# Graph layer with dense count matrices: counts built by halves of the source blocks, interleaved with the products

**Profile.** How to read it: one execution, slowest core, us unless ns; L and a number is a source line. 1 busy time by engine, 2 the same in 40 slices (tenths; PEclk the granted TensorE clock), 3 DMA queues, 4 the chain that set the end, 5 groups by cost and what they waited for, 6 DMA issues and landing times.

```text
span 1783.2 us, 35081 instructions
## 1 busy us (share of the span) xinstructions
PE 1569.7 (88%) x11607; PEld 1216.7 (68%) x11607; DVE 1116.1 (63%) x4250; ACT 792.6 (44%) x2024; POOL 1235.8 (69%) x1268
## 2 busy tenths in 40 slices
PE   1298999889996599999999999999999999999998
PEld 1155566567775377777777777777777777777777
DVE  8743333245541377777777777777777767777775
ACT  4744444333441144444444444444444444444443
POOL 1277777777777777777777777777777777777500
PEclk9999999999997699999999999999999999999999
DMA  6666666655558434444443444444344444434300
GB/s 216 212 180 186 186 189 189 182 176 154 151 157 252 139 116 123 123 123 125 123 124 116 123 125 122 124 123 119 118 124 123 124 124 122 124 114 124 100 19 9
DMA packets 142607, 245.42 MB, mean 138 GB/s; under 512 B 27342, under 2 KB 95358, under 8 KB 142430
## 3 DMA queue, kind: packets, MB, share of 16 engines
q0 software_dynamic: 60240, 164.58, 32.0%
q1 hardware_dynamic: 82190, 78.59, 13.5%
HBM read 210.97 MB, written 32.09 MB: 136 GB/s over the span
## 4 chain that ended last, share of the span: by engine, by line
POOL 43%; PE 26%; issue 15%; DVE 9%; DMA 3%; ACT 2%; POOLq 0%; SPq 0%; DVEq 0%
POOL sb_ring L675 43%; PE ps_expert L968 4%; PE ps_hidden L957 4%; PE ps_hidden L850 3%; PE ps_zone L788 3%; PE ps_zone L790 3%; DMA sb_ring<-xn_table,sb_idx 2%; PE ps_proj L895 2%; PE ps_zone L735 1%; ACT sb_adjacency L1071 1%; PE ps_turned L749 1%; DVE sb_stats L1260 1%; PE ps_turned L743 1%; PE ps_proj L922 1%; DVE sb_arena L1329 1%
## 5 line engine op out<-in xcount | busy, mean ns | idle before, releaser
L675 POOL DMA_INDIRECT sb_ring<-xn_table,sb_idx x1255 | 1227.8, 978 | 443.0 <-issue 434.5
L957 PE MATMUL ps_hidden<-sb_arena 128*128 128x128 f32 x3136 | 430.7, 281 | 0.0
L957 PEld LDWEIGHTS ps_hidden<-sb_arena 128*128 128x128 f32 x3136 | 396.5, 192 | 45.7 <-issue 29.9
L968 PE MATMUL ps_expert<-sb_arena,sb_stage 128*128 128x256 f32 x1568 | 411.0, 385 | 2.7 <-DVE sb_arena L1677 2.1
L1146 ACT ACTIVATE sb_stage<-ps_hidden,sb_b_col 128x128 f32<-128x128 f32 x784 | 244.5, 363 | 340.0 <-PE ps_hidden L957 338.8
L968 PEld LDWEIGHTS ps_expert<-sb_arena,sb_stage 128*128 128x128 f32 x1568 | 268.8, 191 | 26.6 <-issue 5.3
L1677 DVE SCALAR_TENSOR_TENSOR sb_arena<-ps_expert,sb_small,sb_arena 128x256 f32<-128x256 f32 x392 | 188.8, 482 | 74.3 <-PE ps_expert L968 58.1
L788 PE MATMUL ps_zone<-sb_arena,sb_adjacency 128*121 128x256 f16 x686 | 158.5, 275 | 2.2 <-ACT sb_adjacency L1071 2.1
L790 PE MATMUL ps_zone<-sb_arena,sb_adjacency 128*121 128x257 f16 x686 | 158.2, 275 | 0.0
L735 PE MATMUL ps_zone<-sb_ring,sb_onehot 128*32 128x256 f16 (+1 forms) x2126 | 95.8, 280 | 33.5 <-DMA sb_ring<-xn_table,sb_idx 32.8
L735 PEld LDWEIGHTS ps_zone<-sb_ring,sb_onehot 128*32 128x32 f16 x2126 | 40.6, 95 | 90.5 <-issue 85.0
(11 more groups left out here) (185 smaller groups left out, 2164.5 us busy)
## 6 DMA issues: line engine op xcount, KB each, us to landing
sb_ring<-xn_table,sb_idx POOLq DMA_INDIRECT x1255, 2.8
keys_values<-sb_stage SPq DMA_DIRECT2D x49, 256.0 KB, 2.5
sb_stage<-keys_values SPq DMA_DIRECT2D x96, 128.0 KB, 2.9
sb_sums<-x SPq DMA_DIRECT2D x7, 896.0 KB, 10.0
sb_stage<-x SPq DMA_DIRECT2D x49, 128.0 KB
xn_transposed<-sb_stage SPq DMA_DIRECT2D x49, 128.0 KB
sb_arena<-xn_transposed SPq DMA_DIRECT2D x49, 128.0 KB
sb_arena<-x SPq DMA_DIRECT2D x49, 128.0 KB, 3.1
```

The costliest lines, as they stand in the source:

```text
L675: pool.indirect_dma_start(ring3[:, place, 0:2 * D], None, table, bass.IndirectOffsetOnAxis(tile_idx, 0)).then_inc(signal, 16)
L957: mm = pe.matmul(hidden[e % 2][:, j * P:(j + 1) * P], w1_sb[:, e, c, j * P:(j + 1) * P], halves(tokens_t[b % 2])[:, c, :], start=c == 0, s ...
L968: mm = pe.matmul(expert[e % 2][:, 0:D], halves(act_h[e % len(act_h)])[:, c, :], w2_sb[:, e, c, :], start=c == 0, stop=c == KC - 1, skip_gr ...
```

**Starting point.**

| what | before |
|---|---|
| time, median of 3 | 1785.22 us |
| profiled execution, its own time / its span | 1785.23 us / 1783.2 us |
| TensorE (PE) busy | 1569.7 us, 88% |
| VectorE (DVE) busy | 1116.1 us, 63% |
| ScalarE (ACT) busy | 792.6 us, 44% |
| GpSimd (POOL) busy | 1235.8 us, 69% |
| chain that ended last, by engine | POOL 43%, PE 26%, issue 15%, DVE 9%, DMA 3% |
| granted TensorE clock, mean | 0.978 |
| first and last gather start | 72.8 us, 1681.7 us |

**Reference program.**

```python
xn = layernorm(x)
# GraphSAGE: mean over incoming edges, one product, relu, row norm
neigh_sum = segment_sum(xn[src], dst, 6250)
deg = segment_sum(ones, dst, 6250)
g = relu(concat([xn, neigh_sum / max(deg, 1)]) @ W + b);  g = g / max(norm(g), 1e-12)
# linear attention, 8 heads of 32: softmax(q) over features, softmax(k) over nodes
q, k, v = split(xn @ Wqkv);  m = layernorm_gamma((softmax(q) * scale @ (softmax(k)^T v)) @ Wout)
x = x + g + m
# mixture of 8 experts, top 2
t = layernorm(x);  x = x + t + sum_e combine[:, e] * (gelu(t @ w1[e] + b1[e]) @ w2[e] + b2[e])
```

**Modification.** A set's counts are built by half: first all 11 groups for source blocks 0 to 23, then all 11 groups for blocks 24 to 48. Chunks of 3 source blocks of the product alternate with builds: the second half of the set before is multiplied while the first half of this set is built, and this set's first half while its second half is built. The ring of one-hots holds 12 tiles of 276 columns in place of 8 tiles of 540; a batch is 6 tiles (4 for the last of a half), key one-hots are made for one half's columns, and the low one-hots are made once for each half. The planned cost of a build is 0.23 for one half (0.46 for both before). The planned rates of gathered tiles are 4.6 and 3.6 a unit in B1 and B2 (4.4 and 3.4 before) and 2.36 a step in the main phase (2.4 before). Two scratch tensors of the setup lie in another buffer, with one more wait.

```diff
@@ -1,3 +1,4 @@
+import itertools
 import math
 from collections import namedtuple
 from contextlib import ExitStack
@@ -46,10 +47,14 @@
 KEY_COLS = KEYS + KEYS % 2
 HALF_HI = (range(0, BLOCKS // 2), range(BLOCKS // 2, BLOCKS))
 HALF_KEYS = [slice(h.start * GROUP_SPAN, h.stop * GROUP_SPAN) for h in HALF_HI]
+HALF_COLS = KEY_COLS - HALF_KEYS[1].start
 BUILD_BUFS = 3
-DOH_RING = 8
-DOH_BATCH = 4
-MULT_CHUNK = 7
+BUILD_LEAD = 3
+MULT_CHUNK = 3
+BATCH_GROUPS = 3
+BATCH_TILES = BATCH_GROUPS * GROUP_TILES
+HALF_BATCHES = -(-SET_GROUPS // BATCH_GROUPS)
+DOH_RING = 2 * BATCH_TILES
 
 GATHER_TILES = EDGE_TILES - DENSE_TILES
 ZONE_TILES = 16
@@ -79,7 +84,7 @@
 REACH, GROUP_REACH = (P - 1) / 2, (GROUP_SPAN - 1) / 2
 KV_BUFS = 4
 LAG = 2
-assert BLOCKS == CHUNK * CHUNKS and DENSE_TILES % DOH_BATCH == 0
+assert BLOCKS == CHUNK * CHUNKS
 
 C_EYE = P
 C_IOTA = 384
@@ -91,16 +96,16 @@
 HEAD_LINKS = 29
 ROUTE_LINKS, PICK_LINKS = 9, 7
 
-B1_TILES, B2_TILES = 4.4, 3.4
+B1_TILES, B2_TILES = 4.6, 3.6
 B1_DENSE, B2_DENSE = 2.5, 3.1
-BUILD_COST, HI_COST, FINISH_COST = 0.46, 0.23, 0.6
+BUILD_COST, HI_COST, FINISH_COST = 0.23, 0.23, 0.6
 HEAD0_TILES = (4, 4, 8)
-MAIN_RATE, MAIN_CHUNK = 2.4, 8
+MAIN_RATE, MAIN_CHUNK = 2.36, 8
 EARLY_EXPERTS = 6
 PLACE_STEPS = (4, 5, 6)
 
 Unit = namedtuple("Unit", "kind block tiles before after")
-Build = namedtuple("Build", "set group")
+Build = namedtuple("Build", "set half group")
 Mult = namedtuple("Mult", "set chunk")
 Finish = namedtuple("Finish", "set")
 
@@ -142,17 +147,33 @@
     return [j // ZONE_TILES for j in tiles if j % ZONE_TILES == ZONE_TILES - 1 or j == GATHER_TILES - 1]
 
 
+def chunks_of(half):
+
+    hi = HALF_HI[half]
+    stops = [*range(hi.start + MULT_CHUNK, hi.stop - MULT_CHUNK + 1, MULT_CHUNK), hi.stop]
+    return [range(a, b) for a, b in zip([hi.start] + stops, stops)]
+
+
 def dense_pieces():
 
+
     pieces = []
-    for s in range(SETS):
-        for g in range(SET_GROUPS):
-            pieces.append((BUILD_COST, Build(s, g)))
-            if g == 2 and s:
-                pieces.append((FINISH_COST, Finish(s - 1)))
-        for h in range(0, BLOCKS, MULT_CHUNK):
-            pieces.append((HI_COST * MULT_CHUNK, Mult(s, range(h, h + MULT_CHUNK))))
-    return pieces + [(FINISH_COST, Finish(SETS - 1))]
+    for s, half in itertools.product(range(SETS + 1), (0, 1)):
+        builds = [(BUILD_COST, Build(s, half, g)) for g in range(SET_GROUPS)] if s < SETS else []
+        of = s if half else s - 1
+        mults = [(HI_COST * len(c), Mult(of, c)) for c in chunks_of(1 - half)] if 0 <= of < SETS else []
+        pieces += builds[:BUILD_LEAD]
+        if half and s:
+            pieces.append((FINISH_COST, Finish(s - 1)))
+        for m, b in itertools.zip_longest(mults, builds[BUILD_LEAD:]):
+            pieces += [p for p in (m, b) if p]
+    return pieces
+
+
+def builds_through(batch):
+
+    half, n = divmod(batch, HALF_BATCHES)
+    return half * SET_GROUPS + min((n + 1) * BATCH_GROUPS, SET_GROUPS)
 
 
 def plan_b():
@@ -257,7 +278,6 @@
 
 
 USE = {name: n for n, name in enumerate(use_order())}
-HALF_OF = {(s, g, h): (s * SET_GROUPS + g) * 2 + h for s in range(SETS) for g in range(SET_GROUPS) for h in (0, 1)}
 
 
 def windows_of(b):
@@ -325,7 +345,7 @@
         ring = sb("ring", RING * (2 * D + 1), F16)
         onehot = sb("onehot", FAR_OH_RING * P, F16)
         lo_onehot = sb("lo_onehot", DOH_RING * P, F16)
-        key_onehot = sb("key_onehot", DOH_RING * KEY_COLS, F16)
+        key_onehot = sb("key_onehot", DOH_RING * HALF_COLS, F16)
         idx = sb("idx", TILES, I32)
         idx_now = sb("idx_now", ZONE_TILES, I32)
         rel = sb("rel", 2 * TILES, F16)
@@ -423,8 +443,9 @@
         place_row = ring[0:1, PLACE_SLOT * (2 * D + 1):RING * (2 * D + 1)].bitcast(F32)[:, 0:SETS * SET_ROWS]
         before_adj = adj[:, 0:BLOCKS * SET_ROWS // 2 * 2].bitcast(F32)
         far = before_adj[:, 0:TILES]
-        group_rel, group_out, src_hi, src_lo = (
-            before_adj[:, TILES + n * DENSE_TILES:TILES + (n + 1) * DENSE_TILES] for n in range(4))
+        group_rel, group_out = (
+            before_adj[:, TILES + n * DENSE_TILES:TILES + (n + 1) * DENSE_TILES] for n in range(2))
+        src_hi, src_lo = dist[:, 0:DENSE_TILES], dist[:, DENSE_TILES:2 * DENSE_TILES]
 
 
         mean_var = small[:, 0:2 * GROUP_MOST].rearrange("p (b c) -> p b c", c=2)
@@ -761,28 +782,29 @@
             def dense(pieces):
                 for p in pieces:
                     if isinstance(p, Build):
-                        build_group(p.set * SET_GROUPS + p.group)
+                        build_group(p)
                     elif isinstance(p, Mult):
                         multiply(p.set, p.chunk)
                     else:
                         place_set(p.set)
 
-            def build_group(g):
-                pe.wait_ge(dense_onehots, g * GROUP_TILES // DOH_BATCH + 1)
-                for h in (0, 1):
-                    q = g * 2 + h
-                    wait(pe, half_evicted, q - BUILD_BUFS + 1)
-                    keys = HALF_KEYS[h]
-                    for n in range(GROUP_TILES):
-                        place = (g * GROUP_TILES + n) % DOH_RING
-                        mm = pe.matmul(build[q % BUILD_BUFS][:, 0:keys.stop - keys.start], lo_onehot3[:, place, :],
-                                       key_onehot3[:, place, keys], start=n == 0, stop=n == GROUP_TILES - 1,
-                                       skip_group_check=True)
-                    mm.then_inc(half_built, 1)
+            def build_group(p):
+                half = p.set * 2 + p.half
+                q = half * SET_GROUPS + p.group
+                batch, first = half * HALF_BATCHES + p.group // BATCH_GROUPS, p.group % BATCH_GROUPS * GROUP_TILES
+                pe.wait_ge(dense_onehots, batch + 1)
+                wait(pe, half_evicted, q - BUILD_BUFS + 1)
+                keys = HALF_KEYS[p.half].stop - HALF_KEYS[p.half].start
+                for n in range(GROUP_TILES):
+                    place = batch % 2 * BATCH_TILES + first + n
+                    mm = pe.matmul(build[q % BUILD_BUFS][:, 0:keys], lo_onehot3[:, place, :],
+                                   key_onehot3[:, place, 0:keys], start=n == 0, stop=n == GROUP_TILES - 1,
+                                   skip_group_check=True)
+                mm.then_inc(half_built, 1)
 
             def multiply(s, chunk):
-                first_half = chunk.stop <= HALF_HI[0].stop
-                pe.wait_ge(half_evicted, (s + 1) * SET_GROUPS * 2 - first_half)
+                half = chunk.start >= HALF_HI[1].start
+                pe.wait_ge(half_evicted, (s * 2 + half + 1) * SET_GROUPS)
                 wait(pe, set_copied, s)
                 for h in chunk:
                     pe.matmul(set_sum[0:SET_ROWS, 0:D], adj3[:, h, :], rows16[:, h, 0:D], start=h == 0, stop=False,
@@ -1062,14 +1084,13 @@
             def dense(pieces):
                 for p in pieces:
                     if isinstance(p, Build):
-                        for h in (0, 1):
-                            q = (p.set * SET_GROUPS + p.group) * 2 + h
-                            act.wait_ge(half_built, q + 1)
-                            to = adj3[:, HALF_HI[h].start:HALF_HI[h].stop,
-                                      p.group * GROUP_SPAN:(p.group + 1) * GROUP_SPAN]
-                            keys = HALF_KEYS[h].stop - HALF_KEYS[h].start
-                            act.activation(to, build[q % BUILD_BUFS][:, 0:keys].rearrange(
-                                "p (h c) -> p h c", c=GROUP_SPAN), ACT.Copy).then_inc(half_evicted, 1)
+                        q = (p.set * 2 + p.half) * SET_GROUPS + p.group
+                        act.wait_ge(half_built, q + 1)
+                        to = adj3[:, HALF_HI[p.half].start:HALF_HI[p.half].stop,
+                                  p.group * GROUP_SPAN:(p.group + 1) * GROUP_SPAN]
+                        keys = HALF_KEYS[p.half].stop - HALF_KEYS[p.half].start
+                        act.activation(to, build[q % BUILD_BUFS][:, 0:keys].rearrange(
+                            "p (h c) -> p h c", c=GROUP_SPAN), ACT.Copy).then_inc(half_evicted, 1)
                     elif isinstance(p, Mult) and p.chunk.stop == BLOCKS:
                         act.wait_ge(set_summed, p.set + 1)
                         if p.set:
@@ -1445,6 +1466,7 @@
 
 
             dve.wait_ge(idx_landed, 16)
+            dve.wait_ge(edge_chain, 1)
             dve.tensor_scalar(src_hi.bitcast(I32), idx[:, 0:DENSE_TILES], 7, None, ALU.logical_shift_right)
             dve.tensor_scalar(src_lo.bitcast(I32), idx[:, 0:DENSE_TILES], P - 1, None, ALU.bitwise_and)
             dve.tensor_tensor(group_rel, group_out, group_rel, ALU.add).then_inc(edge_chain, 1)
@@ -1457,20 +1479,22 @@
                               GROUP_REACH, None, ALU.add).then_inc(edge_chain, 1)
             dve.wait_ge(edge_chain, 4)
 
-            def make_dense_onehots(n):
-
-                t = n * DOH_BATCH
```

(30 more changed lines are left out.)

**Estimate beforehand.** The prediction took GpSimd's 1255 gathers, run one behind the other, to bound the kernel. Its sum was 1785 - 4 (ring waits) + 0 (compares) + 11 (four more steps) = 1792 us, between 1779 and 1801.

**After the run.** Change in run time: +0.73%.

The kernel with the change takes 1797.84 us (median of 5 runs, 1794.22 to 1799.22) against 1783.87 us before (5 runs, 1782.17 to 1786.93). The ratio is 1.0073, with a 95% interval of 1.006 to 1.0085. The medians lie 14.0 us apart, the spans of the two profiled executions 13.6 us. The profiled execution took 1798.71 us, with a span of 1796.8 us.

The account below looks back on a forecast made before the run.

Parts of the forecast that it names:

- Gathers run one behind the other and set the end: On GpSimd: all 1255 gathers run back to back, stay 1255, and set the kernel's end; TensorE's savings become waiting for gathers.
- The period named with it, 1.33 us: GpSimd's gather row: 1671 us over 1255 gathers, claimed as the time of each from first to last.
- At most 8.5 us of ring waits (GpSimd waiting for TensorE to free a slot) can be won, 3 to 4 will be: GpSimd's idle while TensorE frees ring slots: about 8.5 us in all, of which the sum takes -4 us.
- Compares delay gathers, and the changes in them cancel: VectorE's compares slow gathers by about 35 us; more low one-hots and shorter key compares nearly cancel, -6 to +4, say 0.
- a shorter compare delays less by its square: Key compares, estimated at 1.0 us instead of 1.28, delay GpSimd's gathers less in proportion to the square of their length.
- Four more steps behind the last gather, 2.75 us each, +11 us: Main phase's end: last tiles due in step 354 of 392 instead of 358, so four more 2.75 us steps follow, +11 us.

**What the prediction had right, and what it missed.**

The prediction was 1792 us, 7 us more than the 1785 us its sum starts from. Measured were 1797.84 us against 1783.87 us, 14.0 us more. So the forecast had the direction and half the size. The main cause of the slowdown is the one it named, not the counts built by halves: the plan's new rates make the last gathered tiles due four steps earlier in the main phase (step 354 of 392 and not 358), while GpSimd delivers those tiles no earlier, so more of the main phase stands behind them (101.5 us behind the start of the last gather before, 115.8 us after). Shown by runs: with the three rates put back and the counts still built by halves the kernel took 1783.3 us; with the rates changed and nothing else, 1800.62 us; with the main rate lowered from 2.36 to 2.334, so that the last tiles are due in step 358 again, 1783.02 us; all beside 1784.06 us before.

**Gathers run one behind the other and set the end: right for the gathers, with a limit for the end.** The last gather starts at 1681.7 us before and 1681.0 us after, and GpSimd's gather row is 1227.8 and 1226.9 us busy. What TensorE saves in the builds shortened nothing that the times show: its waits for builds fell by 14.1 us, its waits for gathers rose from 52.7 to 85.3 us, and with the counts by halves at the rates of before the kernel took 1783.3 us. The limit: TensorE waits for a gather for the last time until 1681.57 us before, but until 1667.03 us after (1677.40 us in a second profile). The sums of the last seven tiles, at 1687.14 us, waited for none, so at the very end TensorE's own work sets the time. With the main rate at 2.334 TensorE waits for no gather from 1575.60 us on, so that kernel's last 205 us are set by its own work. The period named with it, 1.33 us, was too long: it divided by 1255 gathers an idle time of which 61 us is the one stretch ahead of the first gather. From first to last start it is 1.283 us. No term of the sum used it.

**At most 8.5 us of ring waits (GpSimd waiting for TensorE to free a slot) can be won, 3 to 4 will be: wrong.** This is the step that failed. The idle that the profile puts down to TensorE is 28 times 0.3 us, the ordinary gap between two gathers, which every gather has. There was nothing to win, and the row is 8.5 us after as well. The total of the waits was read, and not their length. The term should have been 0, not -4.

**Compares delay gathers, and the changes in them cancel: right.** The compares (VectorE making the one-hots) take 26 + 5 us more, and each key compare is shorter (925 ns on average, 1277 before); gathers between 72 and 580 us averaged 1044 ns before and 1036 after. In the trace after, one gather started at 452.27 us inside a compare that ran from 452.14 to 453.15 us, and ended at 453.97, 0.82 us behind the compare's end. The Trainium skill, in "SBUF — State Buffer", section "Who interferes with whom", says that a VectorE instruction with two SBUF inputs contends with a GpSimd instruction that reads SBUF. The trace agrees: the compares read two SBUF tensors, and that gather took 1.70 us where an undisturbed one takes 0.95. The nearly equal gather rows measure the sum of both effects: 1227.9 us with the counts by halves at the rates of before, 1227.8 us before. Neither effect was run alone, and that a shorter compare delays less by its square was not measured.

**Four more steps behind the last gather, 2.75 us each, +11 us: right in kind and in size, but not the whole tail.** The time behind the start of the last gather went from 101.5 to 115.8 us, +14.3. The term left out was the placement of zones: with 839 tiles at 2.36 a step, the last two zones both come due in one step, and TensorE waits 2.97 us between them, since VectorE takes up the first only after a chain of its own. TensorE was busy for 2.03 of the 5 us around that wait. The granted clock fell to 0.70 for the next 5 us, a mix of 2.4 and 1.2 GHz, and the next twelve products took 3.50 us where the twelve behind them took 1.75. Counted from the sums of the last tiles, the tail grew by 15.3 us: 3.0 for the wait, 1.75 for the slow products, and 10.6 for the four steps, near the 11 of the forecast. "TensorE: Matmul & The Clock Gate" of the Trainium skill says in "Part 1: The HAM clock gate (the "warmup" mystery)" that TensorE falls to its lower clock after idle time; the trace agrees, with the 2.97 us of idle time ahead of that stretch. The length of the wait alone does not tell, though: behind a wait of 1.35 us that ended at 1667.03 us the clock was 0.77 from 1670 to 1675 us, and behind one of 1.81 us, with the main rate at 2.4, it stayed at 1.00. With the last zone placed one step later 1.12 us of the wait were left, the clock stayed at 1.00, and the kernel took 1794.97 us against 1798.42 for the change beside it. The intervals of those two overlap, so this share, 3 to 4 us, is read from the traces and only supported by the times.

So the slowdown in the traces, 13.6 us, was 6.6 us more than the 7 of the sum: 4 us for the ring waits that were none and 3.3 for the tail (14.3 and not 11: 4.7 for the wait and the slow products, less 1.4 elsewhere in it), less the 0.7 us by which the last gather started earlier. The forecast time is 5.8 us off and not 7.0, since the sum started from 1785 us and the median before is 1783.87.

**What to carry to other kernels.**

When one engine's stream of fixed work sets the pace, a faster neighbour only waits more; before raising the rate at which a static plan consumes the stream, work out in which step its last item comes due, since everything planned behind that step is added to the stream's end. Lowering the rate so that the last item comes due later shortens the tail until the consumer itself becomes the limit. Its remaining waits tell how near that is. Here, at a rate of 2.334, they were 2.6 us from 700 to 1650 us and none behind 1575.60 us: the limit had been reached, with a time equal to the one before. And read a wait by its longest instance, not by its total: 28 waits of 0.3 us, each as long as the usual gap, are no wait.

**What was not expected of the hardware.**

One gap of TensorE of 3.0 us cost more than its length: the granted clock behind it was 0.70 over 5 us in one profile, and 0.52 over 5 us in a second profile of the same kernel, with about 1.75 us of extra product time in the first. A gap of 1.1 us at the same place left the clock at 1.00. But a wait of 1.35 us elsewhere, until 1667.03 us in the first profile, was followed by a clock of 0.77 over 5 us, and one of 1.8 us with the main rate at 2.4 was not followed by any fall.
